# A vision tower with attention and 32 experts on one core: scores on half the array rows, scatters placed between transposes, two weight buffers loaded ahead

## The chip, the core and the metric

The kernel runs on one core of a Trainium2 chip. The core has a matmul engine (TensorE, PE in the rows; the loading of weights into its array is listed as PEld), a vector engine (VectorE, DVE), a scalar engine (ScalarE, ACT), a third elementwise engine (GpSimd, POOL) and a fifth one that only issues transfers (SyncE, SP). Each runs its own list of instructions in order; they wait for each other through semaphores. Data lies in SBUF (128 partitions) and, for matmul results, in eight PSUM banks. The metric is the time of one execution on the device in microseconds, the median of several.

## The reference

Sixteen images of 96 x 96 x 3 become 36 patches of 768 values each, and with a class token 37 tokens of 256. The patches are normalised and rounded to integers, the patch weights to three values. Then comes one attention block and one mixture of experts, both with a residual.

```
h = tokens(x)                                  # 16 x 37 x 256
a = layernorm(layernorm(h))
q, k = rope((a Wdq) Wuq), rope((a Wdkv) Wuk)   # 16 heads of 64
h = h + softmax(q k^T / 8) (a Wdkv) Wuv Wo
z = layernorm(h)
p = softmax over tokens of (z Wgate + bgate)   # 32 experts, each takes its 8 best tokens
m[e] = sum over the 8 tokens of p * z
o[e] = gelu(m[e] W1[e] + b1[e]) W2[e] + b2[e]  # W1: 256 x 1024, W2: 1024 x 256
h = h + scatter_add(p * o[e] to the 8 tokens)
```

All of it is 32-bit, but for the patch matmul. The weights of the experts are 64 MB and dominate the traffic.

## The kernel before

**Tiling.** Two images make a tile of 101 rows (37 tokens at partition 0, 37 at 64), eight tiles t = 0..7, in two halves of four tiles (eight images, HN = 296 tokens). Sixteen heads make eight pairs m.

**Attention, per half.** `up(half, m)` (L713) gives queries (u = 0) and keys (u = 1) of a pair of heads, each once for the cosine and once for the sine product. DVE multiplies the four banks by the tables (`rope_products`, L1209, a and b for queries and keys). POOL adds a and b (`rotate`, L345): queries into `q_rot`, keys into `k_bd`. `k_bd` is a padded form: for each pair of heads it holds two blocks of 296 columns, the first with the even head's keys on partitions 0 to 63 and zeros below, the second with the odd head's keys on partitions 64 to 127 and zeros above. So one matmul over 128 rows with 74 columns gives both heads' scores of an image (`scores`, L730, 16 matmuls a tile, banks 4 and 5 for pairs 0 to 3 and 4 to 7, a semaphore after each bank). The zeros are written by POOL (`zero_k`, L331, two memsets for each half, the first pair when the first patch tile is rounded, the second pair after the fifth rotation). In the second half DVE takes every other addition for the odd head (`rotate_second`, L1221). Then come DVE's `shift` (maximum and difference per bank), ACT's exponentials, DVE's `row_sums`, POOL's `normalise`, PE's `turn_probs`, and the products with values.

**The loop.** The second half's rotations are interleaved with the first half's scores: for t = 0 to 3 PE does `scores(t)`, `up(1, 2t+1)`, `turn_probs(t-1)`, `up(1, 2t+2)` (L891), DVE does `shift(t)`, `rope_products`, `row_sums(t)`, `rotate_second`, `rope_products` (L1368), and POOL `rotate`, `normalise(t)`, `residual`, `rotate` (L384). The scores of tiles 4 to 7 stand between the products of the first half (L901 to L913).

**Warm-up products.** `keep_warm(n, b)` (L644) issues n matmuls with the identity whose results nobody reads; 32-bit matmuls are listed as two records each.

**Experts.** Eight groups of four experts (`group`, PE, L1025): first product (W1, 256 rows in two parts c), GELU on ACT, eight transposes in two halves kk of four (L1064, DVE copies each half out), second product (W2, two halves kk, L1076), and DVE keeps the result in `o_sb`. Weights pass through a ring of ten buffers of 2 MB, four buffers a group (`load`, SP, L256). In groups 2 to 6 a buffer holds two experts whole, so that a product's first half needs both of its buffers; in groups 0, 1 and 7 a buffer holds one part of all four experts. Nine buffers are `w_ring`, of which the last NBUF - 1 - EARLY also hold the attention part's data (`scr`); the tenth is `r_z`. SP loads EARLY = 4 buffers at the start, behind the inputs, five more when the last scores are done (L281), the tenth when the attention sums are done (L288), and each later one when its buffer is free. The last buffer, 31, comes in two transfers.

**Scatter.** Results go to the tokens by matmuls with the selection weights, 16 of 256 columns each for all images, into banks 4 to 7. Groups 0 to 5 are moved into `o_all` by eight small transfers each from ACT (`move_out`, L1444, ahead of the next group's GELUs) and scattered together by `scatter_moved` (L992), which stands between the two halves of group 6's second product. Group 6 is scattered by `scatter_direct(0)` (L998), between the two halves of group 7's first product, and group 7 by `scatter_direct(1)` at the end; then DVE adds the residual and SP stores.

## Time and profile before

| what | value |
|---|---|
| runs | 310.35, 311.52, 312.35 us; median 311.52 us |
| profiled execution | 312.58 us, span from first to last instruction 310.8 us |
| mean granted clock of TensorE | 0.967 |
| PE busy | 268.2 us (86%), 2378 records |
| DVE, ACT, POOL busy | 144.5, 76.1, 69.7 us |
| DMA | 77.05 MB, mean 248 GB/s |
| chain that ended last | PE 47%, DVE 22%, DMA 16% |

Busy times of PE are of pipelined instructions whose ends are modelled, so a busy PE isn't a PE at its peak. A row of the chain or of a timeline is start, duration, engine, line, operation; "x8" joins eight records; what stands in square brackets is idle time of that engine just before, and what ended it. The patches and rotations take the first 77 us, the loop of scores and rotations goes to 99 us, the rest of attention and the router to 176 us, and the experts to the end.

### The profile page before, as it was taken

How to read it: one execution, taken by the hardware profiler on the slowest of the kernel's cores; microseconds unless marked ns; L12 is line 12 of the kernel's file. 1: busy time of each engine (PE TensorE's matmuls, PEld its weight loads, DVE VectorE, ACT ScalarE, POOL GpSimd, SP SyncE). 2: the span in 40 equal slices, each digit the busy share in tenths (PEclk: the TensorE clock that was granted, in tenths of full speed). 3: DMA queues.
4: the chain of work that ended last, by engine and by line, in shares of the span. 5: the costliest groups of instructions: out<-in, count | busy, mean ns of one | idle time of the engine just before them, and what ended most of it. 6: DMA issues, size and time to landing. Idle time of an engine off the chain costs nothing.

```text
span 310.8 us, 5760 instructions
## 1 busy us (share of the span) xinstructions
PE 268.2 (86%) x2378; PEld 165.3 (53%) x2378; DVE 144.5 (46%) x383; ACT 76.1 (24%) x148; POOL 69.7 (22%) x77
## 2 busy tenths in 40 slices
PE   0299889998999999999998989798898949959984
PEld 0298655575566766665566553544445335424352
DVE  4898988894999555248447310102111010310014
ACT  3528557113031434552220130110101010100000
POOL 4050337957899313103000200000000000000000
PEclk9999999999999969999999999999999987968999
DMA  7999970000000000999436089999999999999903
GB/s 215 391 331 400 407 288 0 2 0 3 1 2 2 0 2 0 363 389 419 201 121 244 7 336 422 404 413 407 400 417 393 412 402 421 401 409 407 353 8 120
DMA packets 16138, 77.05 MB, mean 248 GB/s; under 512 B 1840, under 2 KB 2768, under 8 KB 10736
## 3 DMA queue, kind: packets, MB, share of 16 engines
q1 hardware_dynamic: 15344, 76.28, 63.0%
q10 hardware_dynamic: 768, 0.39, 0.5%
q8 instruction: 19, 0.31, 0.4%
q14 instruction: 7, 0.06, 0.1%
HBM read 75.28 MB, written 0.92 MB: 245 GB/s over the span
## 4 chain that ended last, share of the span: by engine, by line
PE 47%; DVE 22%; DMA 16%; ACT 5%; ACTq 3%; issue 3%; SPq 3%; POOL 1%; DVEq 0%; POOLq 0%
DMA w_ring<-in_w 13%; PE bank L1076 8%; PE bank L787 6%; PE bank L726 4%; PE bank L778 4%; PE bank L989 4%; ACTq L1451 3%; PE bank L1045 3%; PE bank L801 3%; DVE w_ring L1217 3%; DMA tab<-in_tables 3%; PE bank L648 2%; PE bank L1064 2%; SPq L276 2%; PE bank L745 2%
## 5 line engine op out<-in xcount | busy, mean ns | idle before, releaser
L648 PEld LDWEIGHTS bank<-tab 128*128 128x128 f32 x340 | 41.9, 200 | 11.2 <-issue 10.2
L648 PE MATMUL bank<-tab 128*128 128x128 f32 x340 | 45.0, 288 | 2.3 <-DVE small L1148 1.6
L1428 DVE COPY r_p<-bank 128x512 f32<-128x512 f32 x16 | 11.1, 692 | 66.5 <-PE bank L1064 66.5
L1076 PE MATMUL bank<-w_ring,r_p 128*32 128x256 f32 x480 | 33.7, 423 | 6.0 <-DMA w_ring<-in_w 6.0
L633 ACT ACTIVATE r_p<-bank 128x512 f32<-128x512 f32 x16 | 8.9, 595 | 106.3 <-PE bank L1045 93.1
L1076 PEld LDWEIGHTS bank<-w_ring,r_p 128*32 128x32 f32 x480 | 17.3, 120 | 20.7 <-issue 12.8
L1045 PE MATMUL bank<-w_ring,r_pt 128*32 128x512 f32 x224 | 27.4, 595 | 0.7 <-DMA w_ring<-in_w 0.6
L1433 DVE COPY r_ot<-bank 128x256 f32<-128x256 f32 x8 | 3.4, 425 | 42.1 <-PE bank L1076 42.1
L1217 DVE TENSOR_TENSOR w_ring<-bank,tab 128x296 f32<-128x296 f32 x48 | 20.2, 458 | 5.8 <-PE bank L726 5.5
L726 PE MATMUL bank<-w_ring 128*64 128x296 f32 x128 | 19.4, 423 | 2.3 <-ACT ckv_dup L464 1.3
L787 PE MATMUL bank<-r_ot,r_av 128*128 128x296 f32 x64 | 20.0, 437 | 0.0
L726 PE MATMUL bank<-ckv_dup,w_ring 128*64 128x296 f32 x128 | 19.0, 415 | 0.0
L1064 PE MATMUL bank<-tab,r_p 128*128 128x128 f32 x64 | 11.1, 295 | 8.0 <-DVE r_p L1428 6.8
L1045 PEld LDWEIGHTS bank<-w_ring,r_pt 128*32 128x32 f32 x224 | 7.1, 109 | 18.9 <-issue 18.6
L955 PE MATMUL bank<-r_av 128*128 128x512 f32 x32 | 15.9, 618 | 0.0
L787 PEld LDWEIGHTS bank<-r_ot,r_av 128*128 128x128 f32 x64 | 10.9, 189 | 8.9 <-issue 5.8
L367 POOL TENSOR_TENSOR r_p<-r_p,small 101x592 f32<-101x592 f32 x8 | 10.6, 1328 | 19.7 <-DVE small L1246 19.6
L1064 PEld LDWEIGHTS bank<-tab,r_p 128*128 128x128 f32 x64 | 8.3, 193 | 10.4 <-DVE r_p L1428 8.3
L778 PE MATMUL bank<-r_pt,ckv_both 37*128 37x296 f32 x64 | 12.7, 498 | 1.2 <-ACT r_pt L488 1.0
L359 POOL TENSOR_TENSOR w_ring<-w_ring 64x296 f32<-64x296 f32 x16 | 13.3, 828 | 0.9
L726 PEld LDWEIGHTS bank<-ckv_dup,w_ring 128*64 128x64 f32 x128 | 9.1, 135 | 7.0 <-DVE r_ot L1217 0.3
L726 PEld LDWEIGHTS bank<-w_ring 128*64 128x64 f32 x128 | 7.9, 136 | 8.4 <-DVE r_ot L1217 2.1
(158 smaller groups left out, 388.4 us busy)
## 6 DMA issues: line engine op xcount, KB each, us to landing
w_ring<-in_w SPq DMA_DIRECT2D x28, 2048.0 KB, 24.1
r_z<-in_w SPq DMA_DIRECT2D x3, 2048.0 KB, 26.1
w_ring<-in_x SPq DMA_DIRECT2D x4, 672.0 KB, 10.7
w_ring<-in_w SPq DMA_DIRECT2D x2, 1024.0 KB, 20.9
w_ring<-in_wup SPq DMA_DIRECT2D x1, 1536.0 KB, 12.2
r_av<-in_wvo SPq DMA_DIRECT2D x1, 1536.0 KB, 19.0
out<-resid SPq DMA_DIRECT2D x4, 224.0 KB, 2.5
w_ring<-in_tokw SPq DMA_DIRECT2D x1, 768.0 KB, 8.5
```

What stands on the lines that cost most here:

```text
L359: pool.tensor_tensor(k_bd[half][p, m, i, :], rope_a[n % 2][p, 1, :], rope_b[n % 2][p, 1, :], ALU.add).then_inc(s_rot, 1)
L648: mm(bank[b][:, 0:128], ident[:, :], ident[:, :], start=True, stop=True)
L726: last = mm(bank[2 * u + j][64 * i:64 * i + 64, 0:HN], w[:, m, i, 32 * j:32 * j + 64], rhs, start=True, stop=True)
L778: mm(bank[par + 2 * (b % 2)][:, 0:HN], ckv_both[rows, b, :], pT[rows, :, b * S:(b + 1) * S], start=True, stop=True).then_inc(s_zz, 1)
L787: last = mm(bank[2 + c][:, 0:HN], wo_sb[:, m, c * 128:(c + 1) * 128], oT[:, m % 2, :], start=(m == 0), stop=(m == NM - 1))
L955: mm(bank[n][:, :], sel_sb[:, 128 * gr:128 * (gr + 1)], bias1[:, n * 512:(n + 1) * 512], start=True, stop=False, skip_group_check=True)
L989: return mm(bank[4 + t // 2][64 * i:64 * i + S, (t % 2) * D:(t % 2 + 1) * D], pm, o, start=start, stop=stop, skip_group_check=True)
L1045: last = mm(bank[n][32 * j:32 * j + 32, :], mT[:, c, GE * gr + j, :], w1_part(gr, c, j, n), start=False, stop=(c == 1), skip_group_check=True)
L1064: last = tr(bank[2][:, (k % 4) * 128:(k % 4 + 1) * 128], hg[:, k:HID:8], ident[:, :])
L1076: last = mm(bank[3][32 * j:32 * j + 32, 0:D], hT[:, k, 32 * j:32 * j + 32], w2_part(gr, k, j), start=False, stop=(k == 7), skip_group_chec ...
L1217: v.tensor_tensor(dst[:, u, :].rearrange("p (b s) -> p b s", b=HB), bank[2 * u + j][:, 0:HN].rearrange("p (b s) -> p b s", b=HB), table, A ...
L1428: v.tensor_copy(hT[:, 4 * k:4 * k + 4, :].rearrange("p k n -> p (k n)"), bank[2][:, :]).then_inc(s_the, 1)
```

## The change

The keys lose their padding. `q_rot` and `k_bd` become one tile `qk_rot` for each half, with queries and keys of a pair of heads next to each other, the even head on partitions 0 to 63 and the odd head on 64 to 127. Both `zero_k` calls and `rotate_second` go. `rotate` is one POOL addition of 592 columns. `scores` issues 32 matmuls a tile, each over 64 rows and with 37 columns, alternating between the row halves; the even heads go to bank 4, the odd ones to bank 5, and both semaphore counts come at the end. `shift` reads the new order.

EARLY is 2: two buffers are loaded at the start, seven after the last scores, and `scr` grows by 8192 columns, in which the tiles no longer share space with each other (but for `cq`, which lies on the patch weights). `ckv_dup` is zeroed by DVE at its start instead of by POOL.

`scatter_moved` moves ahead of group 6's second product: 6 matmuls behind the first half of the transposes, 10 behind the second. `scatter_direct(0)` moves behind group 7's first product: 6 matmuls in the place of the warm-up products, 4 behind the first half of the transposes, 6 behind the second.

```diff
-EARLY = 4
+EARLY = 2
...
-            def zero_k(half):
-                pool.wait_ge(s_xq, NT if half else 1)
-                pool.memset(k_bd[half][0:64, :, 1, :], 0.0).then_inc(s_kbz, 1)
...
-                pool.memset(k_bd[half][64:128, :, 0, :], 0.0).then_inc(s_kbz, 1)
...
-                pool.wait_ge(s_prod, 4 * n + 2)
-                pool.tensor_tensor(q_rot[half][:, m, :], rope_a[n % 2][:, 0, :], rope_b[n % 2][:, 0, :], ALU.add).then_inc(s_rot, 1)
                 pool.wait_ge(s_prod, 4 * n + 4)
-                for i in range(2 - half * (m % 2)):
...
-                    pool.tensor_tensor(k_bd[half][p, m, i, :], rope_a[n % 2][p, 1, :], rope_b[n % 2][p, 1, :],
-                                       ALU.add).then_inc(s_rot, 1)
+                pool.tensor_tensor(qk_rot[half][:, m, :, :], rope_a[n % 2], rope_b[n % 2], ALU.add).then_inc(s_rot, 1)
...
             def scores(t):
...
-                for g in range(2):
-                    for mq in range(4):
-                        for i in range(2):
...
-                            last = mm(bank[4 + g][64 * i:64 * i + S, mq * 2 * S:(mq + 1) * 2 * S],
-                                      q_rot[half][:, m, b * S:(b + 1) * S], k_bd[half][:, m, :, b * S:(b + 1) * S],
-                                      start=True, stop=True)
-                    last.then_inc(s_sc, 1)
+                for m in range(NM):
+                    for i in range(2):
+                        for par in range(2):
+                            b, p = 2 * (t % 4) + i, slice(64 * par, 64 * par + 64)
+                            last = mm(bank[4 + par][64 * i:64 * i + S, m * S:(m + 1) * S],
+                                      qk_rot[half][p, m, 0, b * S:(b + 1) * S], qk_rot[half][p, m, 1, b * S:(b + 1) * S],
                                       start=True, stop=True)
+                            if m == NM - 1 and i == 1:
+                                last.then_inc(s_sc, 1)
...
-                        if gr == 7:
-                            scatter_direct(0, stop=False)
                 if gr:
                     pe.wait_ge(s_oe, gr)
-                keep_warm(6, 3)
+                if gr == 7:
+                    scatter_direct(0, False, 0, 6)
+                else:
+                    keep_warm(6, 3)
...
                     last.then_inc(s_th, 1)
+                    if gr == 6:
+                        scatter_moved(6 * kk, (6, B)[kk])
+                    elif gr == 7:
+                        scatter_direct(0, False, (6, 10)[kk], (10, B)[kk])
...
-                    if kk == 0 and gr == 6:
-                        for k in range(2):
-                            pe.wait_ge(s_ob[k], 32 * GE * (NG // 2 - 1))
-                        pe.wait_ge(s_pml, 4)
-                        scatter_moved()
...
+            v.memset(ckv_dup[:, :], 0.0).then_inc(s_bank, 1)
...
-                dve.wait_ge(s_prod, 4 * n + 4)
-                v.tensor_tensor(k_bd[1][64:128, m, 1, :], rope_a[n % 2][64:128, 1, :],
-                                rope_b[n % 2][64:128, 1, :], ALU.add).then_inc(s_rotd, 1)
```

How PE's instructions stand in groups 6 and 7, before: the first product of group 6 (L1045), its warm-up products (L648), transposes (L1064), the bias row (L1066), the second product (L1076), the moved scatter (L989 that reads `r_lo`, which is `o_all`), then group 7 (L955 is its first bias).

```order
L1045 MATMUL bank<-w_ring,r_pt 32x512 x16
L648 MATMUL bank<-tab 128x128 x6
L1064 MATMUL bank<-tab,r_p 128x128 x8
L1066 MATMUL bank<-r_av 128x256
L1076 MATMUL bank<-w_ring,r_p 32x256 x16
L989 MATMUL bank<-r_lo,ckv_both 37x256 x16
L1076 MATMUL bank<-w_ring,r_p 32x256 x16
L955 MATMUL bank<-r_av 128x512 x2
L1045 MATMUL bank<-w_ring,r_pt 32x512 x8
L989 MATMUL bank<-r_ot,ckv_dup 37x256 x16
L1045 MATMUL bank<-r_z,r_pt 32x512 x8
L648 MATMUL bank<-tab 128x128 x6
```

The same place after the change, up to the last group of products (the lines are the changed file's: L1013 first product, L617 warm-up, L1033 transposes, L955 scatter, L1049 second product, L921 bias):

```order
L617 MATMUL bank<-tab 128x128 x6
L1033 MATMUL bank<-tab,r_p 128x128 x4
L955 MATMUL bank<-r_lo,ckv_both 37x256 x6
L1033 MATMUL bank<-tab,r_p 128x128 x4
L955 MATMUL bank<-r_lo,ckv_both 37x256 x10
L1039 MATMUL bank<-r_av 128x256
L1049 MATMUL bank<-w_ring,r_p 32x256 x32
L921 MATMUL bank<-r_av 128x512 x2
L1013 MATMUL bank<-w_ring,r_pt 32x512 x8
L1013 MATMUL bank<-r_z,r_pt 32x512 x8
L955 MATMUL bank<-r_ot,ckv_dup 37x256 x6
L1033 MATMUL bank<-tab,r_p 128x128 x4
```

Behind these rows stand 4 scatter matmuls, 4 transposes, 6 scatter matmuls and the last second product. Both scatters left the places between halves of products and stand between and behind the transposes; the two halves of each product are now adjacent.

POOL's list from the fourth rotation of the first half to its sixth, before (L353 queries, L359 keys, L333 and L337 the zeroing of the second half's padded keys):

```order
L353 TENSOR_TENSOR w_ring<-w_ring,r_ot 128x296
L359 TENSOR_TENSOR w_ring<-w_ring,r_ot 64x296 x2
L353 TENSOR_TENSOR w_ring<-w_ring 128x296
L359 TENSOR_TENSOR w_ring<-w_ring 64x296 x2
L333 MEMSET w_ring 64x8x296
L337 MEMSET w_ring 64x8x296
L353 TENSOR_TENSOR w_ring<-w_ring,r_ot 128x296
L359 TENSOR_TENSOR w_ring<-w_ring,r_ot 64x296 x2
```

And POOL's list from the fourth rotation on, after the change (L332 is the one addition, L351 the zeroing of the gaps in the probabilities):

```order
L332 TENSOR_TENSOR w_ring<-w_ring,r_ot 128x592
L332 TENSOR_TENSOR w_ring<-w_ring 128x592
L332 TENSOR_TENSOR w_ring<-w_ring,r_ot 128x592
L332 TENSOR_TENSOR w_ring<-w_ring 128x592
L351 MEMSET r_p 128x16x27
L332 TENSOR_TENSOR w_ring<-w_ring,r_ot 128x592
```

The memsets left the list, and each rotation is one instruction.

## Rows read from the trace of the kernel before

**Rows 1.** Chain of waits, last part: start us, duration us, what.
```profile
236.06 40.06 DMA w_ring<-in_w
...
279.89 4.30 PE bank L989 x32
...
289.83 3.58 PE bank L989 x32
```
**Rows 2.** Timeline of PE, groups 6 and 7.
```profile
276.25 3.64 PE L1076 MATMUL bank<-w_ring,r_p 128*32 128x256 f32 x32 [2.93 <-DMA w_ring<-in_w]
...
293.34 1.92 PE L1045 MATMUL bank<-r_z,r_pt 128*32 128x512 f32 x16
...
298.09 0.71 PE L1064 MATMUL bank<-tab,r_p 128*128 128x128 f32 x4 [0.85 <-DVE r_p L1428]
...
299.17 3.66 PE L1076 MATMUL bank<-w_ring,r_p 128*32 128x256 f32 x64
```
**Rows 3.** Line L274, the last half buffer: duration, start, time to landing.
```profile
L274 SPq DMA_DIRECT2D w_ring<-in_w x1: 4907/4907/4907, 277.5 to 277.5; - x1
...
DMA to landing us min/median/max: 19.5/19.5/19.5
```
**Rows 4.** Stretches: busy us of each engine, granted clock (PEclk), DMA share, GB/s.
```profile
109.00:110.00 1.00, 1.00 (x5) 0.60 (x4) 0.67 (x2) 0.43 (x2) 0.94 (x1) 0.50 0.00 0
...
274.00:276.00 2.00, 0.00 (x0) 0.00 (x0) 0.00 (x0) 0.00 (x0) 0.00 (x0) 0.62 1.00 401
```
**Rows 5.** Timelines of DVE, POOL, PE and ACT, 18 to 25 us.
```profile
18.04 2.63 DVE L1158 TENSOR_SCALAR w_ring<-w_ring,small 102x768 f32<-102x768 f32 x1
...
18.18 2.07 POOL L333 MEMSET w_ring<- 64x2368 f32 x1 [14.01 <-DVE r_pt L1161]
...
19.67 3.13 PE L648 MATMUL bank<-tab 128*128 128x128 f32 x26
23.15 0.44 PE L659 MATMUL bank<-ident_b,r_pt 102*128 102x102 bf16 x6 [0.35 <-DVE r_pt L1161]
...
24.83 0.94 ACT L429 ACTIVATE r_pt<-w_ring,tab 102x768 bf16<-102x768 f32 x1 [0.53 <-DVE w_ring L1167]
```
**Rows 6.** Timelines of DVE and PE, 61 to 69 us.
```profile
61.34 1.90 DVE L1112 TENSOR_SCALAR small<-small 101x8 int32<-101x8 int32 x1
...
62.22 4.73 PE L648 MATMUL bank<-tab 128*128 128x128 f32 x40
67.26 1.36 PE L685 MATMUL bank<-tab,r_z 101*128 101x101 f32 x8 [0.30 <-DVE r_z L1203]
68.97 1.22 PE L726 MATMUL bank<-w_ring 128*64 128x296 f32 x8 [0.35 <-DVE w_ring L1217]
```
**Rows 7.** Timeline of DVE at its start.
```profile
0.92 2.11 DVE L1121 MEMSET bank<- 128x512 f32 x4 [0.92 <-PEq L1512]
6.17 1.94 DVE L1131 TENSOR_REDUCE small<-w_ring 102x1 f32<-102x768 f32 x2 [3.14 <-DMA w_ring<-in_x]
```
**Rows 8.** Timeline of DVE in the loop, and the stretch around it (PE, PEld, DVE, ACT, POOL).
```profile
87.87 0.47 DVE L1225 TENSOR_TENSOR w_ring<-w_ring,r_ot 64x296 f32<-64x296 f32 x1
...
94.18 0.47 DVE L1225 TENSOR_TENSOR w_ring<-w_ring,r_ot 64x296 f32<-64x296 f32 x1
...
80.00:100.00 20.00, 19.03 (x221) 12.52 (x222) 19.50 (x48) 3.95 (x9) 19.23 (x23) 1.00 0.01 1
```
**Rows 9.** Timeline of PE: scores of tile 6, router products, and what follows each.
```profile
122.34 1.23 PE L745 MATMUL bank<-w_ring 128*37 128x74 f32 x32
123.40 0.67 PE L801 MATMUL bank<-r_z,r_av 128*64 128x296 f32 x4
...
150.34 0.52 PE L846 MATMUL bank<-ckv_dup,tab 128*32 128x37 f32 x32
150.78 0.72 PE L801 MATMUL bank<-r_z,r_av 128*64 128x296 f32 x4
```
**Rows 10.** The stretch from the last scores to the first freed buffer (DMA share last but one).
```profile
123.40:178.50 55.10, 51.75 (x390) 32.89 (x388) 28.07 (x109) 16.96 (x42) 5.86 (x5) 1.00 0.64 246
```

More of the change, by code:

```diff
@@ L226, in vit_tower @@
         BACK = (6, 7, 6, 7, 6, 7, 4, 5)
-        def rotated(n):
-            late = max(n + 1 - NM, 0)
-            return 3 * min(n + 1, NM) + 5 * (late // 2) + 3 * (late % 2)
-        def rotated_q(n):
-            return rotated(n - 1) + 1
         block = ctx.enter_context(nc.Block())
@@ L324, in _ @@
         def _(pool):
+            pool.memset(ones, 1.0).then_inc(s_pool0, 1)
+            pool.wait_ge(s_pool0, 1)
             pool.memset(resid[96:XROWS, :, :], 0.0).then_inc(s_rz, 1)
             pool.wait_ge(s_rz, 1)
-            pool.memset(ones, 1.0).then_inc(s_pool0, 1)
-            pool.memset(ckv_dup[:, :], 0.0).then_inc(s_pool0, 1)
-            def zero_k(half):
-                pool.wait_ge(s_xq, NT if half else 1)
-                pool.memset(k_bd[half][0:64, :, 1, :], 0.0).then_inc(s_kbz, 1)
-                pool.wait_ge(s_kbz, 2 * half + 1)
-                pool.memset(k_bd[half][64:128, :, 0, :], 0.0).then_inc(s_kbz, 1)
-                pool.wait_ge(s_kbz, 2 * half + 2)
             def residual(t):
@@ L731, in scores @@
                 half = t // 4
-                pe.wait_ge(s_rot, rotated((half + 1) * NM - 1))
-                if half:
-                    pe.wait_ge(s_rotd, NM // 2)
-                pe.wait_ge(s_kbz, 2 * half + 2)
+                pe.wait_ge(s_rot, (half + 1) * NM)
                 if t == 0:
@@ L990, in scatter, with scatter_moved, scatter_direct @@
                           start=start, stop=stop, skip_group_check=True)
-            def scatter_moved():
-                for b in range(B):
+            def scatter_moved(lo, hi):
+                for k in range(2):
+                    pe.wait_ge(s_ob[k], 32 * GE * (NG // 2 - 1))
+                pe.wait_ge(s_pml, 4)
+                for b in range(lo, hi):
                     scatter(b, pm_e[:, b, :], o_all[:, b % HB, :], b // 2 % 2 == 0, False)
-            def scatter_direct(g, stop):
+            def scatter_direct(g, stop, lo=0, hi=B):
                 pe.wait_ge(s_oe, NG - 1 + g)
-                for b in range(B):
+                for b in range(lo, hi):
                     last = scatter(b, pm_last[:, g, b, :], o_sb[:, g, :], False, stop)
@@ L1213, in rope_products @@
                     if n >= 2:
-                        dve.wait_ge(s_rot, rotated(n - 2) if u else rotated_q(n - 2))
+                        dve.wait_ge(s_rot, n - 1)
                     for j, (dst, table) in enumerate(((rope_a[n % 2], cos_v), (rope_b[n % 2], sin_v))):
```

45 lines of the change are left out of this document (15 added, 30 removed).

## The prediction, made before the changed kernel ran

> **What bounds the kernel now.** I read the chain of waits from its end first, then the PE timeline of the last stretch, then the stages before it. The chain says that from 236.06 us on a weight transfer sets the pace for 40.06 us [rows 1]; PE starts the second products of group 6 at 276.25 us, after 2.93 us without work, when the transfer has landed [rows 2]. From there no wait on a transfer is listed: the chain is PE work, in it two blocks of scatter products, 4.30 us at 279.89 and 3.58 us at 289.83 [rows 1]. So three things set the end: when the weight stream resumes after the attention part, how long it takes, and what PE still does behind it. The last half buffer was issued at 277.5 and landed 19.5 us later, at 297.0 [rows 3], but PE reaches the product that needs it only at about 302: the group that ends with it starts at 299.17 and takes 3.66 us [rows 2], and the half buffer feeds its last quarter. **The stream leaves room for an end of PE's products about 5 us earlier, no more.** An earlier attention part moves PE and stream together, because the stream resumes when group 0 frees its first buffer.
>
> **The scatters.** Landing times between 276.25 (buffer 27) and 297.0 (the end of buffer 31) are interpolated: 20.75 us for four buffers, 5.19 us each, so buffer 28 at 281.4, 29 at 286.6, 30 at 291.8. All in the old run's time.
> Group 6: the 32 records of the moved scatter go behind the two halves of the transposes. At the 3.58 us that the other 32 need [rows 1] they fill the 2.93 us before 276.25 and the 0.85 us that PE waits between two halves of transposes [rows 2] (the row is group 7's; group 6 has the same gap): 3.6 against 3.8 us, so they leave the path, and what stood behind them is 4.30 us earlier. Group 7's first half of products ended at 289.83, where the scatter began [rows 1]; less 4.30 that is 285.5, and the second half needs buffer 29 at 286.6. PE waits there at least 1.1 us. At full clock through group 6 it waits up to 2.9 us.
> From 286.6: the old run needed 5.83 us from the start of that half (293.34) to the last group of products (299.17) [rows 2]. Now 12 scatter records (12 x 0.112 = 1.34 us) take the place of 12 warm-up records, which costs nothing; 8 records (0.90) stand in the 0.85 us gap, +0.05; 12 more (1.34) stand where PE did not wait, +1.34. That makes 7.2 us: the last group starts at 293.8, its last quarter waits until 297.0 instead of starting at 296.5, and it ends at 297.9 instead of 302.83: a gain of 4.9 us. That is the upper bound.
> The lower one comes from the clock. In the stretch from 274 to 276 us, in PE's wait of 2.93 us, the granted clock was 0.62 on average [rows 4]; after that wait the same 32 records took 3.64 us that otherwise fill half of a 3.66 us block [rows 2]. If the wait at 286.6 costs the clock in the same way (1.2 instead of 2.4 GHz), the half block behind it loses 1.8 us and the scatter behind that part of its speed; I put 2.4 us for all. PE's own path, 297.4, becomes 299.8, and the gain 3.0. A wait of up to 2.9 us is nearest to the row of 2.93, so I take **3.0 us**, bounds 3.0 and 4.9. Nothing is gained if the rows that the moved scatter reads arrive late (a rival).
>
> **POOL's memsets and additions.** The zeroing of the padded keys goes (four memsets), and so do the two or three additions for each pair of heads, for one of 592 columns. The first two memsets run from 18.18 us; the DVE step beside them takes 2.63 us [rows 5], where its neighbours take 0.6, and the next one nearly as much; 3.8 us for both is the upper bound. But PE has warm-up products from 19.67 for 3.13 us, to 22.8, and its next transposes, at 23.15, had waited 0.35 us [rows 5]. What the fourth tile gains is set by ACT: its rounding at 24.83 waited 0.53 us for the DVE [rows 5], and without that wait it follows on the copy in front of it, which starts 0.35 us earlier with the transposes. Together **0.9 us**; lower bound 0.35.
> The second pair ran until 63.2: the DVE step at 61.34 took 1.90 us, where the like of it takes about 0.2. Three more behind it were stretched by some 0.5 us each beside POOL's additions; 3.3 us in all is the upper bound. Here PE has 40 warm-up records from 62.22 for 4.73 us, to 66.95; the transposes behind them waited 0.30 us, and the next products at 68.97 another 0.35 [rows 6]. So **0.65 us**, lower bound 0. The Trainium skill (SBUF — State Buffer, section SBUF: two separate sides) has VectorE and GpSimd share a port pair that one instruction holds until it is done, which would let one long addition hold the DVE longer than a short one; the 1.90 us that end with the memset fit it, and no run here shows the long addition.
> The memset of the doubled latents goes to the DVE's start, before the first patches land: 1616 columns at the rate of its four memsets of 512 (2.11 us) are 1.7 us, hidden in the 3.14 us that it waits there [rows 7]; without that cover it would cost 1.7.
>
> **The loop at 77 to 99 us.** One round is 6.31 us (87.87 to 94.18) and the DVE has no gap in it; the addition that leaves it is 0.47 us, with its issue 0.5. But from 80 to 100 us PE was busy 19.03 of 20 us, and POOL 19.23 [rows 8]. PE can give back 5% of 6.31, or 0.3 us a round, before it is the bound; POOL, with one addition in place of two or three, no longer is. Three rounds: **0.9 us**, bounds 0 and 2.0 (the addition counted four times). The DVE must now wait for all of a block of scores instead of its first half, about 0.1 us in the first round, which the next rounds hide behind the products.
>
> **The scores themselves.** 16 matmuls of 74 columns (32 records) take 1.06 us (122.34 to 123.40), 66 ns each. The new block has 32 of 37 columns on four quarters of the array. The nearest rows: the router's 16 matmuls of 37 columns on four column strips take 0.44 us (150.34 to 150.78) [rows 9], 27.5 ns each, so 32 take 0.88. That is 0.18 less than before; I keep 0.1 for each of the last four blocks, which lie on the chain, and have **0.4 us**. The upper bound of a block is 32 x 66 ns = 2.1 us, if halves of rows don't run side by side. The Trainium skill (TensorE: Matmul & The Clock Gate, section Wait — 56ns, not 53.3ns?) states that starts are never closer than about 25 ns, however few the columns. Per matmul the 27.5 ns agree with it; per record (64 x 25 ns) a block would be 1.6 us and the sum below 0.6 us.
>
> **Two buffers loaded early instead of four.** Two transfers more, 10.4 us, follow the last scores. Between 123.40 and 178.50 us the DMA engines were busy 0.64 of 55.1 us [rows 10], so 19.8 us were idle, and the tenth buffer has to wait for the attention sums in any case. Cost nothing, while that cover lasts; 10.4 us if it were gone.
>
> **Sum.** 3.0 + 0.9 + 0.65 + 0.9 + 0.4 = 5.85 us. The profiled run took 312.58 us (span 310.8 and 1.8 around it), 1.06 more than the median of 311.52. 312.58 - 5.85 = 306.7; on the footing of the median **305.7 us**.
>
> **Rivals.** (1) The clock stays up in the tail, and the half-speed stretch around 108 to 114 us [rows 4], not priced above, shrinks: 1.9 us more from the tail, up to 2 from there: 302 to 304. For it: group 6 has no wait left in front of it. Against: PE's wait in group 7 is as long as those that cost the clock.
> (2) The scores are slower than the router's: every 0.1 us on a block costs about 0.75 us (four rounds and four later blocks, the first partly hidden). By the page's 25 ns a record, 0.72 x 7.5 = 5.4 us go: 311. At 2.1 us a block, 1.22 x 7.5 = 9.2 us go: 314.9, slower than before. It decides from 0.88 + 0.78 = 1.66 us a block on. For it: twice the instructions for the same work. Against: strips run side by side in [rows 9].
> (3) The moved scatter waits for its rows. The last eight moves to o_all are issued by ACT just ahead of group 6's GELUs, and no row shows when they land. They now are wanted some 8 us earlier, with the second transposes and all of group 6 queued behind the wait. At worst the tail gains nothing: 308.7. Against: moves of 8 KB, and 1.1 to 2.9 us of slack before buffer 29.
> (4) The two postponed loads are not hidden: the stream starts group 0 late, up to 10.4 - 5.85 = 4.5 us slower, 316. It decides when idle time falls from 19.8 below 10.4 us.
>
> **Chances.** The forecast (304 to 308) 50 in 100; (1) 22; (2) 14, four of them at the far end; (3) 7; (4) 3; 4 for a mixture. What a measurement can tell is about 1%, 308.4 to 314.6 us: faster 0.79 (the forecast, (1), half of (3) and of the mixtures, and the mild part of (2)), same 0.14, slower 0.07. The range, 301.5 to 310.0, reaches down into (1) and up into the milder part of (2) and (3).
>
> **What would show it.** In the new profile: no scatter row behind 276 us (less the shift) in group 6, and a PE wait on a transfer between the two halves of group 7's first products; the last group of products waiting for the last half buffer, or else a clock of half around it; a block of scores near 0.9 us; rounds of 6.0 us with PE full; DVE steps of 0.6 us where 2.6 stood, with PE still starting its second transposes near 22.8; a DMA stream that resumes about 2.9 us earlier. Blocks of scores over 1.6 us, or a PE wait in group 6's transposes, would make it wrong.

## The result, and the profile after

The changed kernel takes **301.08 us** (median of 4 executions, 300.29 to 301.96) against 311.94 for the kernel before in the same series: ratio 0.966, 95% interval 0.961 to 0.971. It is faster, as forecast, by 10.9 us instead of 5.85, and 0.4 us below the range. The two profiled executions are 312.58 us and 301.85 us (span 299.8 and 2.05 around it).

Where the time went, by the start of the same piece of PE work in both profiles (us):

| piece of work | before | after | gained up to here | gained since the row above |
|---|---|---|---|---|
| first block of scores | 76.28 | 74.66 | 1.62 | 1.62 |
| last block of scores | 122.34 | 116.25 | 6.09 | 4.47 |
| first products of group 0 | 176.56 | 170.10 | 6.46 | 0.37 |
| last second products, group 7 | 299.17 | 288.09 | 11.08 | 4.62 |

First the start, answering [rows 5] and [rows 6]: timelines of PE, DVE and POOL (start us, duration us, engine, line, operation, tiles, shapes, number of records, idle time ahead and what ended it).
```profile
18.46 0.67 DVE L1128 TENSOR_SCALAR w_ring<-w_ring,small 102x768 f32<-102x768 f32 x1
...
20.54 0.43 PE L628 MATMUL bank<-ident_b,r_pt 102*128 102x102 bf16 x6
...
25.81 0.44 PE L628 MATMUL bank<-ident_b,r_pt 102*128 102x102 bf16 x6
...
60.82 1.44 POOL L332 TENSOR_TENSOR w_ring<-w_ring,r_ot 128x592 f32<-128x592 f32 x1 [2.44 <-DVE r_ot L1187]
...
60.99 1.30 DVE L1080 TENSOR_SCALAR small<-small 101x8 int32<-101x8 int32 x1
...
66.47 0.86 PE L654 MATMUL bank<-tab,r_z 101*128 101x101 f32 x8
67.26 1.22 PE L695 MATMUL bank<-w_ring 128*64 128x296 f32 x8
```
The DVE step that took 2.63 us takes 0.67. PE's second-half transposes at 66.47 and the products at 67.26 wait for nothing; both had waited. The step of 1.90 us is now 1.30 and ends with POOL's addition (60.82 + 1.44).

The loop and the scores, answering [rows 8] and [rows 9]: DVE and PE.
```profile
74.66 0.80 PE L710 MATMUL bank<-w_ring 64*37 64x37 f32 x64
...
87.13 0.46 DVE L1196 TENSOR_REDUCE small<-bank 101x8 f32<-101x296 f32 x1
...
93.07 0.46 DVE L1196 TENSOR_REDUCE small<-bank 101x8 f32<-101x296 f32 x1
...
92.19 0.80 PE L710 MATMUL bank<-w_ring 64*37 64x37 f32 x64
...
80.00:100.00 20.00, 19.49 (x387) 12.97 (x384) 17.11 (x43) 4.42 (x9) 16.62 (x16) 1.00 0.01 2
...
107.00:110.00 3.00, 2.98 (x77) 1.84 (x76) 2.57 (x6) 0.79 (x3) 0.00 (x0) 1.00 0.02 5
...
116.25 0.80 PE L710 MATMUL bank<-w_ring 64*37 64x37 f32 x64
116.97 0.72 PE L767 MATMUL bank<-r_z,r_av 128*64 128x296 f32 x4
```
A round takes 5.94 us (87.13 to 93.07; 6.31 before) and PE is the full engine: 19.49 of 20 us, the DVE 17.11. A block of scores takes 0.72 us (116.25 to 116.97) where it took 1.06. And from 107 to 110 us the granted clock is 1.00, where before it fell to 0.50 [rows 4].

The tail, answering [rows 1] to [rows 3]: PE, the line of the last half buffer, and the stretch with the wait in group 7.
```profile
267.83 2.36 PE L955 MATMUL bank<-r_lo,ckv_both 128*37 128x256 f32 x20
...
270.74 3.66 PE L1049 MATMUL bank<-w_ring,r_p 128*32 128x256 f32 x64
...
276.25 1.92 PE L1013 MATMUL bank<-w_ring,r_pt 128*32 128x512 f32 x16
280.49 1.92 PE L1013 MATMUL bank<-r_z,r_pt 128*32 128x512 f32 x16 [2.31 <-DMA r_z<-in_w]
...
288.09 3.71 PE L1049 MATMUL bank<-w_ring,r_p 128*32 128x256 f32 x64
...
278.00:282.00 4.00, 1.69 (x20) 0.42 (x16) 0.00 (x0) 0.38 (x1) 0.00 (x0) 1.00 1.03 409
...
L264 SPq DMA_DIRECT2D w_ring<-in_w x1: 4922/4922/4922, 271.6 to 271.6; - x1
...
DMA to landing us min/median/max: 19.0/19.0/19.0
```
Group 6 has no wait for a buffer left ahead of its second products, the one long wait for a buffer is where the forecast put it, between the halves of group 7's first products, and behind it the clock is 1.00 all the same. The last half buffer lands at 271.6 + 19.0 = 290.6 us. The last products, started at 288.09, hardly wait for it: the load of their weights stands still for 0.32 us, and the block takes 3.71 us where it took 3.66 [rows 2]. The chain of waits ends in transfers up to 280.49 us:
```profile
215.20 31.13 DMA w_ring<-in_w
246.33 34.11 DMA r_z<-in_w
280.49 1.92 PE bank L1013 x16
```

### The profile page after: what moved, and what is told of

It is laid out like the page before. It is cut to its first block, busy times and chain, and to the rows that moved or that the text cites. A ratio compares the mean times of both kernels' runs of the same rounds, so it can differ in the third digit from the quotient of the medians.

```text
span 299.8 us, 6195 instructions
## 1 busy us (share of the span) xinstructions
PE 259.0 (86%) x2622; PEld 158.2 (53%) x2622; DVE 137.4 (46%) x380; ACT 76.1 (25%) x148; POOL 46.7 (16%) x44
## 3 DMA queue, kind: packets, MB, share of 16 engines
q1 hardware_dynamic: 15344, 76.28, 65.8%
## 4 chain that ended last, share of the span: by engine, by line
PE 54%; DMA 25%; DVE 11%; ACT 4%; issue 2%; ACTq 2%; SPq 1%; POOL 0%; DVEq 0%; POOLq 0%
DMA r_z<-in_w 11%; DMA w_ring<-in_w 10%; PE bank L695 10%; PE bank L617 7%; PE bank L753 6%; PE bank L1049 5%; PE bank L1013 4%; PE bank L767 3%; DMA tab<-in_tables 3%; PE bank L744 3%; PE bank L955 3%; ACTq L1413 2%; PE bank L1033 2%; PE bank L725 2%; PE bank L710 2%
## 5 line engine op out<-in xcount | busy, mean ns | idle before, releaser
L617 PEld LDWEIGHTS bank<-tab 128*128 128x128 f32 x328 | 41.2, 203 | 10.1 <-issue 9.3
L617 PE MATMUL bank<-tab 128*128 128x128 f32 x328 | 44.2, 291 | 2.1 <-DVE small L1118 1.6
L1390 DVE COPY r_p<-bank 128x512 f32<-128x512 f32 x16 | 11.1, 692 | 68.2 <-PE bank L1033 68.2
L1049 PE MATMUL bank<-w_ring,r_p 128*32 128x256 f32 x480 | 30.9, 397 | 2.7 <-DMA w_ring<-in_w 2.7
L1013 PE MATMUL bank<-w_ring,r_pt 128*32 128x512 f32 x224 | 27.4, 595 | 1.6 <-DMA w_ring<-in_w 1.5
L1049 PEld LDWEIGHTS bank<-w_ring,r_p 128*32 128x32 f32 x480 | 16.3, 114 | 16.0 <-issue 6.8
L1013 PEld LDWEIGHTS bank<-w_ring,r_pt 128*32 128x32 f32 x224 | 7.3, 109 | 19.6 <-issue 19.3
L1033 PE MATMUL bank<-tab,r_p 128*128 128x128 f32 x64 | 11.2, 297 | 6.6 <-DVE r_p L1390 5.4
L921 PE MATMUL bank<-r_av 128*128 128x512 f32 x32 | 15.9, 618 | 0.0
L753 PEld LDWEIGHTS bank<-r_ot,r_av 128*128 128x128 f32 x64 | 10.9, 189 | 8.9 <-issue 5.8
L332 POOL TENSOR_TENSOR w_ring<-w_ring 128x592 f32<-128x592 f32 x8 | 11.9, 1488 | 18.6 <-DVE w_ring L1187 18.6
L1033 PEld LDWEIGHTS bank<-tab,r_p 128*128 128x128 f32 x64 | 8.3, 194 | 9.9 <-DVE r_p L1390 7.0
L332 POOL TENSOR_TENSOR w_ring<-w_ring,r_ot 128x592 f32<-128x592 f32 x8 | 11.5, 1444 | 10.8 <-DVE r_ot L1187 10.8
L744 PE MATMUL bank<-r_pt,ckv_both 37*128 37x296 f32 x64 | 11.2, 436 | 1.5 <-ACT r_pt L457 1.0
L339 POOL TENSOR_TENSOR r_p<-r_p,small 101x592 f32<-101x592 f32 x8 | 9.6, 1197 | 16.6 <-DVE small L1209 16.6
## 6 DMA issues: line engine op xcount, KB each, us to landing
r_av<-in_wvo SPq DMA_DIRECT2D x1, 1536.0 KB, 19.8
```

Of the source, the lines that this page charges most:

```text
L332: pool.tensor_tensor(qk_rot[half][:, m, :, :], rope_a[n % 2], rope_b[n % 2], ALU.add).then_inc(s_rot, 1)
L339: pool.tensor_tensor(p, p, ssum[0:ROWS, t % 2, :].unsqueeze(2).broadcast_to([ROWS, H, S]), ALU.mult).then_inc(s_pn, 1)
L617: mm(bank[b][:, 0:128], ident[:, :], ident[:, :], start=True, stop=True)
L744: mm(bank[par + 2 * (b % 2)][:, 0:HN], ckv_both[rows, b, :], pT[rows, :, b * S:(b + 1) * S], start=True, stop=True).then_inc(s_zz, 1)
L753: last = mm(bank[2 + c][:, 0:HN], wo_sb[:, m, c * 128:(c + 1) * 128], oT[:, m % 2, :], start=(m == 0), stop=(m == NM - 1))
L921: mm(bank[n][:, :], sel_sb[:, 128 * gr:128 * (gr + 1)], bias1[:, n * 512:(n + 1) * 512], start=True, stop=False, skip_group_check=True)
```

## Experiments

Ratios are to the kernel before, with 95% intervals; "clock" is the granted clock of a stretch or, where said so, its mean over an execution.

**The scatters alone.** The kernel before, with the scatter edits of the change and nothing else.
```diff
-                        if gr == 7:
-                            scatter_direct(0, stop=False)
...
+                if gr == 7:
+                    scatter_direct(0, False, 0, 6)
...
+                    if gr == 6:
+                        scatter_moved(6 * kk, (6, B)[kk])
+                    elif gr == 7:
+                        scatter_direct(0, False, (6, 10)[kk], (10, B)[kk])
...
-                        scatter_moved()
```

> The kernel before, with nothing but the new places of the scatter products. Theory: the tail's share of the change is 4.6 us (the second products of group 7 moved by 11.1 us between the two profiles, the first products of group 0 by 6.5). The weight stream resumes where it did, its last half buffer lands at about 297.0 us of the run, and PE ends about 1.2 us behind it instead of 5.8: 4.6 us faster, ratio 0.985. Rival, the forecast's own step: PE's wait between the halves of group 7's first products (it stands at about 286 us here) brings the granted clock to half, and the gain is 3.0 us, ratio 0.990, with a clock below 0.7 in the 3 us behind that wait.

Measured: 308.05 us, ratio 0.988 (0.984 to 0.993), 3.7 us.
```profile
285.64 1.92 PE L1047 MATMUL bank<-r_z,r_pt 128*32 128x512 f32 x16 [2.04 <-DMA r_z<-in_w]
...
296.56 1.07 PE L1083 MATMUL bank<-w_ring,r_p 128*32 128x256 f32 x16 [0.52 <-DMA w_ring<-in_w]
```
In the profile PE waits 2.04 us between the halves of group 7, the clock from 282 to 296 us is 1.00, and the last products wait 0.52 us for the last half buffer. The forecast's step, half clock behind that wait, does not happen in this profile either. From group 0's first products to the last scatter the profile is 4.5 us shorter than the one before (122.34 against 126.88). The timings alone don't choose between the two theories: the interval (2.3 to 5.1 us) holds both.

**The attention part alone.** The changed kernel with the scatters at the old places.
```diff
+                        if gr == 7:
+                            scatter_direct(0, stop=False)
...
+                    if kk == 0 and gr == 6:
...
+                        scatter_moved()
```


> The changed kernel with the scatter products back at their old places. Theory: the attention part's share is 6.4 us, of it about 2.5 us because PE stays at full clock where it ran at half speed before (107 to 114 us). Then this run is 6.4 us faster than before, ratio 0.979, the first products of group 0 start near 170.1 us, and the clock is 1.00 from 95 to 115 us. Rival: the clock there had nothing to do with the new scores and additions, it falls again in this run, and the gain is about 4 us, ratio 0.987.

Measured: 304.61 us, ratio 0.979 (0.973 to 0.984), 6.7 us; group 0 begins at 169.32 us and the clock is 1.00 from 96 to 116 us. The theory holds in the profile, and the timings fit it. In this run PE waits 2.96 us ahead of group 6's second products, and there the clock falls to 0.50.

**Filling the waits ahead of the half-speed stretch.** The kernel before, with 6 warm-up products in and ahead of the first half's values; then with 2 only.
```diff
             turn_probs(3)
+            pe.wait_ge(s_prod, 8 * NM)
+            keep_warm(2, 2)
             for b in range(HB):
                 values(0, b)
+                if b < 4:
+                    keep_warm(1, 7)
```


> The kernel before, with 2 warm-up products (128x128) ahead of the values of the first half and one behind each of its first four products, where PE waits for ACT and for the DVE. Theory: the half-speed stretch of 107 to 114 us costs 2 to 2.5 us because PE had waits just ahead of it; with the waits filled the clock stays 1.00 there and the run is about 2 us faster, ratio 0.993, although PE does 6 products (1.4 us at full clock) more. Rival: the waits ahead are not what lets the clock fall; it falls all the same, and the run is 0 to 1 us slower.

Measured: 312.75 us, ratio 1.004 (1.000 to 1.008). The clock is 1.00 from 96 to 116 us in the profile, but the four products between the values cost what the clock gives: the values took 7.8 us, more than the 7.4 of the profile before. So the clock is up and nothing is gained. Further on the profile has a wait with 7.6 us of unbroken work ahead of it, and the clock falls to 0.50 behind it all the same (these 32 records take 3.64 us elsewhere):
```profile
264.44 5.34 PE L1049 MATMUL bank<-w_ring,r_pt 128*32 128x512 f32 x32 [2.76 <-DMA w_ring<-in_w]
```
The second version leaves them out (only the upper two added lines):

> The kernel before, with 2 warm-up products only, in the 0.51 us that PE waits ahead of the first values at 104 us. They cost nothing there. Theory: the waits ahead of and in the values together let the clock fall at 107 to 110 us; with the longest of them filled it stays up in most executions, the mean clock rises by about 0.011 and the time falls by 2 us, ratio 0.993. Rival: it falls all the same, ratio 1.00.

Measured: 312.94 us, ratio 1.001 (0.997 to 1.004): the rival's value, not the theory's. The profiled execution, though, kept the clock and so has its price:
```profile
76.90 1.20 PE L745 MATMUL bank<-w_ring 128*37 128x74 f32 x32
...
95.19 1.19 PE L745 MATMUL bank<-w_ring 128*37 128x74 f32 x32
...
120.73 1.23 PE L745 MATMUL bank<-w_ring 128*37 128x74 f32 x32
...
110.00:114.00 4.00, 3.98 (x48) 2.63 (x49) 3.01 (x7) 1.12 (x4) 0.89 (x1) 1.00 0.00 0
```
From the first to the last block of scores it takes 43.83 us at full clock; the profile before took 46.06 with the half-speed stretch, 2.23 us more. Two other profiles with the old attention part and half speed there (the scatters alone, and the warm-up products in group 6) took 45.37 and 45.43, 1.5 to 1.6 us more, so 2.2 is the top of what the stretch costs. But the timings don't show a gain: the mean clock of ten executions rose from 0.973 to 0.977 only, and in the profiled one the two half-speed stretches of the tail (252 to 260 and 273 to 280 us) were there. Two products in one wait do not keep the clock reliably, and what the old attention part would take if they did is not measured.

**Warm-up products in group 6's wait.** The kernel before, ahead of the bias product.
```diff
+                if gr == 6:
+                    keep_warm(10, 3)
                 mm(bank[3][:, 0:D], sel_sb[:, 128 * gr:128 * (gr + 1)], bias2, start=True, ...
```


> The kernel before, with 10 warm-up products (2.3 us at full clock) behind the transposes of group 6, in the 2.93 us that PE waits there for a weight buffer [rows 2]. The old places of the scatters stay. Theory: the half clock behind that wait costs 1.8 us (the 32 records of 276.25 us took 3.64 us where full clock needs 1.83), and PE's work sets the end from there: 1.8 us faster, ratio 0.994, clock 1.00 from 274 to 282 us. Rival: the clock falls anyway or the stream, not PE, sets the next start, which takes the gain back: no difference.

Measured: 310.59 us, ratio 0.994 (0.990 to 0.998); the 32 records behind the wait take 1.93 us, the clock is 1.00 from 270 to 296 us. The theory holds: about 1.9 us (0.5 to 3.2 by the interval) can be had in the tail without moving a scatter.

**The memsets back.** The changed kernel, with POOL's four memsets of 64x2368 onto columns that nothing reads.
```diff
+            zero_spare(0)
             for t in range(4):
                 residual(t)
             for m in range(NM):
                 rotate(0, m)
+                if m == 4:
+                    zero_spare(1)
```


> The changed kernel with POOL's two pairs of memsets back, at the places where they stood, now onto columns that nothing reads. Theory: between the profiles before and after, the first block of scores came 1.6 us earlier, and the memsets (with DVE steps of 2.63 and 1.90 us beside them) are what it came from: here it starts near 76.1 us instead of 74.3 to 74.7, and the run is 1.6 us slower than the changed kernel, ratio to before 0.970. Rival: the longer additions of GpSimd and the one addition in place of two made that difference; then the first block of scores stays at 74.7 us or earlier, ratio 0.966 or lower.

Measured: 303.68 us, ratio 0.972 (0.964 to 0.979); the first scores begin at 76.08 us. In the eight profiles without the memsets they begin at 73.58 to 74.75 us, 74.2 on average. DVE steps of 2.39 and 2.50 us are back beside the first pair, and one of 2.06 beside the second. This execution happened to start early; from the first transposes of the patches (19.20 us) to the first scores it takes 56.88 us, where the changed kernel takes 54.12, so the memsets cost 2.8 us there. The profile bears the theory out; the timings alone don't, as their interval also holds the rival's 0.966.

**The DVE's addition back.** The changed kernel, with 64x296 added once a round.
```diff
                 row_sums(t)
+                n = NM + 2 * t + 1
+                dve.wait_ge(s_prod, 4 * n + 4)
+                v.tensor_tensor(scr[64:128, 18688 + 296 * t:18688 + 296 * (t + 1)], rope_a[n % 2][64:128, 1, :],
+                                rope_b[n % 2][64:128, 1, :], ALU.add)
```


> The changed kernel with the addition of 64x296 that the DVE did once a round put back, onto columns that nothing reads. Theory: with the addition gone PE is the bound of a round (5.93 us, DVE waits 0.17 us in it), so 0.47 us of DVE work and its issue bring a round to about 6.25 us, 1.0 to 1.3 us for four, ratio to before 0.969 to 0.970; PE gets its waits in the rounds back. If these waits are what let the clock fall behind the rounds, the granted clock is half somewhere between 104 and 116 us, and 1.5 to 2.5 us more go, ratio 0.976. Rival: the loop's gain was POOL's (one long addition for two or three); the rounds stay at 5.9 us and the ratio at 0.966.

Measured: 306.88 us, ratio 0.983 (0.978 to 0.989), 5.3 us slower than the changed kernel by the two ratios. POOL and DVE in one round:
```profile
78.30 1.44 POOL L332 TENSOR_TENSOR w_ring<-w_ring,r_ot 128x592 f32<-128x592 f32 x1 [1.70 <-DVE r_ot L1187]
...
79.21 0.85 DVE L1337 TENSOR_TENSOR w_ring<-w_ring,r_ot 64x296 f32<-64x296 f32 x1
...
110.00:114.00 4.00, 4.00 (x74) 2.37 (x74) 2.26 (x6) 1.18 (x3) 0.00 (x0) 0.50 0.00 0
```
The addition takes 0.85 us instead of the 0.47 of [rows 8] and ends 0.3 us after POOL's long one (79.74 us). Rounds grow to 6.68 us (scores at 79.69 and 86.37), 0.75 each where 0.3 was expected, and the clock is half from about 107.6 to 114.4 us. So removing the DVE's addition was not a detail beside the merged one: begun while the long addition runs, the short one costs more than it did before.

**The halves of the rows one after the other.** The changed kernel, same products, other order.
```diff
-                for m in range(NM):
-                    for i in range(2):
-                        for par in range(2):
+                for par in range(2):
+                    for m in range(NM):
+                        for i in range(2):
```


> The changed kernel with the same 32 score products of a block in another order: all of the lower 64 array rows first, then all of the upper 64, instead of in turn. Theory: a block takes 0.73 us because the two halves of the rows work side by side; one after the other it takes about twice as long, 1.4 us, 0.7 us more on each of about 7.5 blocks on the path: 5 us slower than the changed kernel, ratio 0.982. Rival: the starts of products set the 22.8 ns of each, whatever their place; then a block stays at 0.73 us and the ratio at 0.966.

Measured: 307.47 us, ratio 0.985 (0.979 to 0.991). A block takes 1.17 us instead of 0.73:
```profile
86.46 1.24 PE L710 MATMUL bank<-w_ring 64*37 64x37 f32 x64
87.63 1.22 PE L695 MATMUL bank<-w_ring 128*64 128x296 f32 x8
...
92.83 1.24 PE L710 MATMUL bank<-w_ring 64*37 64x37 f32 x64
```
So the place of a product counts, not only its start: side by side saves 0.44 us a block, less than the 0.7 expected. The rounds are 6.37 us, 0.44 more as well, and the clock is half from about 108.5 to 115.3 us here too. From the first to the last block of scores it takes 47.24 us, 5.65 more than the changed kernel: 3.1 for seven longer blocks, the rest beside the half-speed stretch.

**A later buffer in group 7.** The changed kernel, one more transfer of 0.39 MB ahead of that buffer.
```diff
+                if q == 29:
+                    sp.dma_start(r_av[:, 2304:3072], w1[0:1, 0:128, 0:768].rearrange("e p h -> (e p) h")).then_inc(s_extra, 16)
                 load(q)
```


> The changed kernel with one more transfer (128x768, 0.39 MB, into columns that are free by then) ahead of the weight buffer for the second half of group 7's first products, so that this buffer and all behind it land 0.95 us later. PE's wait between the two halves becomes about 3.2 us instead of 2.31. Theory: whether the clock falls in this wait decides over the tail. Waits of 2.69 us and more (before the second products of groups 5 and 6) were followed by half clock, those of 2.31 and 2.04 us were not. So here the granted clock is half for some us behind the wait, and the run is 0.95 us (the transfer) and 1 to 2 us (the clock) slower than the changed kernel, ratio to before 0.973 to 0.976. Rival: the clock stays because of the work ahead of the wait, however long that is; then only the transfer counts, ratio 0.969.

Measured: 302.78 us, ratio 0.970 (0.964 to 0.976).
```profile
248.37 0.60 PE L1043 MATMUL bank<-r_av 128*128 128x256 f32 x2
250.37 4.91 PE L1053 MATMUL bank<-w_ring,r_p 128*32 128x256 f32 x56 [1.40 <-DMA w_ring<-in_w]
...
282.78 1.92 PE L1017 MATMUL bank<-r_z,r_pt 128*32 128x512 f32 x16 [3.38 <-DMA r_z<-in_w]
...
282.00:284.00 2.00, 1.22 (x12) 0.42 (x16) 0.00 (x0) 0.09 (x1) 0.00 (x0) 1.00 1.03 409
284.00:286.00 2.00, 2.00 (x20) 0.63 (x12) 0.00 (x0) 1.11 (x2) 0.00 (x0) 1.00 1.02 395
```
My theory of the wait's length falls, and the time is the rival's. A wait of 3.38 us, longer than any that had cost the clock in the profiles until then, kept it; one of 1.40 us in the same profile (ahead of the second products of group 5) lost it, 0.61 and 0.54 in the four us behind. What differs is the work ahead: the wait of 3.38 follows on 12 us of unbroken PE work (266.99 to 279.40); the one of 1.40 began 1.2 us after another of 1.21. The waits of 2.93 [rows 2] and of 2.96 (the attention part alone) followed on one of 0.85. But the rival is not shown to be the whole rule: waits of 2.76 us (the waits filled, above) and 2.85 us (no buffer loaded ahead, below) lost the clock though 7.6 us of unbroken work stood ahead, and waits of 1.48 and 1.08 us in the same two profiles kept it with one of 0.85 and 1.21 close ahead. Length alone does not decide; what does stays open.

**No buffer loaded ahead.** The changed kernel with one number changed.
```diff
-EARLY = 2
+EARLY = 0
```

> The changed kernel with no weight buffer loaded ahead of the attention part instead of 2, so that two transfers more (10.4 us) follow the last scores. In the profile of the changed kernel the DMA engines moved the postponed buffers from 117 us on, were then nearly idle from 160 to 170 us (0.39 of that stretch busy) and resumed at 172. The forecast's step: such loads cost nothing while that idle time covers them, so the ratio stays at 0.966. Rival: the bias and selection rows, issued at 152.6 us behind the buffers, now land behind them, at about 166 us or later, where PE wants them at 162.4; then PE waits some 4 to 5 us there and the ratio is 0.980 to 0.983.

Measured: 310.91 us, ratio 0.995 (0.992 to 0.998), 9.6 us slower than the changed kernel run beside it (301.35 us, below).
```profile
161.49 0.52 PE L812 MATMUL bank<-ckv_dup,tab 128*32 128x37 f32 x32
170.16 1.22 PE L921 MATMUL bank<-r_av 128*128 128x512 f32 x1 [8.15 <-DMA r_av<-in_pick]
```
PE waits 8.15 us for the bias and selection rows, which are issued behind the buffers, and the clock is half behind this wait (to about 173 us). The rival holds, at twice its price.

**Fewer warm-up products.** The changed kernel with 5 instead of 9 ahead of the fifth block of scores and 2 in the wait ahead of the values; and **the changed kernel once more**, beside it.
```diff
-            keep_warm(9, 7)
+            keep_warm(5, 7)
             scores(4)
             turn_probs(3)
+            pe.wait_ge(s_prod, 8 * NM)
+            keep_warm(2, 2)
```


> The changed kernel with 5 warm-up products instead of 9 ahead of the fifth block of scores (its keys are there at 97.9 us of the profile, the 9 products end at 98.75) and 2 in the wait of 0.51 us ahead of the first values. Theory: the values start 0.4 us earlier (the probabilities of the block before set them then), and as PE has no more waits there the clock stays: 0.4 us faster than the changed kernel, ratio 0.965. Rival: fewer warm-up products let the clock fall in the values in more executions than the two others save: 1 to 2 us slower, ratio 0.970.

> The changed kernel itself once more, beside the others on this chip, for the spread of its mean clock. Theory: half of the difference to the kernel before is clock. Over 32 executions of the kernel before, the time follows the mean granted clock by about 2.2 us for each 0.01; the changed kernel's mean clock is 0.98 to 0.99 against 0.973, worth 2 to 4.4 us, and the rest, 6.5 to 7 us, is there at equal clock. Rival: the clock is a matter of the single execution, not of the kernel; then more executions of the changed kernel give a mean clock of about 0.973 as well, and a ratio near 0.978.

Measured: 300.41 us, ratio 0.963 (0.959 to 0.967), and 301.35 us, ratio 0.967 (0.962 to 0.973). The version with fewer warm-up products is the fastest here, 0.9 us, but the intervals overlap: same or a little faster, and the theory's 0.4 us can't be told from that. Its mean clock was 0.994 in all 6 executions; the changed kernel's was 0.971 to 0.994. Over ten executions of the changed kernel the mean clock is 0.988 and the time 301.9 us; over 55 of the kernel before 0.973 and 312.5 us, where time falls by 2.1 us for 0.01 of clock (a straight line through the 55). Read at 0.988 the line gives 309.5: so 3.0 of the 10.6 us go with the clock and 7.6 are there at equal clock. The rival (a clock of 0.973, ratio 0.978) falls, and the theory's half was too much. The line is an estimate; it doesn't show that the clock alone makes the difference along it.

## Why the prediction fell short, step by step

Three steps of the sum failed. It cut the scatters from 4.9 to 3.0 us for a half clock behind PE's wait in group 7, and the clock stayed at 1.00: 4.6 us. It put the half-speed stretch at 107 to 114 us at nothing, and that stretch was gone: up to 2.2 us. And it allowed 0.4 us for the shorter scores, which gave 1.85.

| step | forecast | measured | by |
|---|---|---|---|
| memsets and additions ahead of the loop | 1.55 | 1.62 | the first scores |
| loop, first to fourth block of scores | 0.9 | 0.76 | 18.29 us (with 2 warm-up products, full clock) against 17.53 |
| scores from the fourth block on | 0.4 | 1.85 | 25.54 against 24.06 us to the last block, and 0.37 behind |
| half-speed stretch, 107 to 114 us | 0 | 2.2 | 46.06 against 43.83 us |
| scatters | 3.0 | 4.6 | last products less group 0 |
| sum | 5.85 | 11.1 (10.7 in the times of the two profiled executions) | |

**What bounds the kernel: right.** The stream leaves room for about 5 us and no more; 4.6 were used. With the scatters alone PE waits 0.52 us for the last half buffer; with the whole change the block that needs it is 0.05 us longer than one that doesn't wait.

**The scatters: mechanism right, the clock wrong.** The move was worked out to 4.9 us and then cut to 3.0 by the sentence "If the wait at 286.6 costs the clock in the same way". It did not: 2.31, 2.04 and 3.38 us of waiting there all kept full clock. The choice took the row that was nearest in length. The rows of 274 to 276 us had a second wait just ahead of them, in group 6 as in group 7 [rows 2]:
```profile
272.18 0.71 PE L1064 MATMUL bank<-tab,r_p 128*128 128x128 f32 x4 [0.85 <-DVE r_p L1428]
```
The new wait has none: 12 us of unbroken work stand ahead of it. That this is the reason is argued and not shown, since two waits behind 7.6 us of unbroken work lost the clock.

**The half-speed stretch: left at zero.** It stood in [rows 4] and was named in rival (1), but no term of the sum asked why it was there. Seven profiles with the new attention part and the short loop show half speed around 107 us in one (107 to 110.5 us, in the run with the later buffer, where it cost 1.6 us); the three profiles with the old part and its waits unfilled all do, from 107.2, 111.0 and 109.7 us; both with a lengthened loop do, to 114 or 115 us. So, as far as these few profiles tell, the stretch goes with the kernel and with chance. What of the change keeps the clock isn't settled: with the halves apart PE had hardly a gap in its rounds and still lost it. The Trainium skill (TensorE: Matmul & The Clock Gate, section What's actually happening) says that the place where the clock rises at a kernel's start differs from run to run of one kernel. The fall here does likewise: the attention part is the same in those three kernels, and the clock falls at three places.

**Memsets: the sum right by luck.** From the first to the fourth tile's transposes the eight profiles without memsets take 5.27 or 5.28 us, the five of the old attention part 5.78 to 6.73, 6.22 on average: 0.95 us, as forecast (0.9). From there to the first scores it is 48.82 to 48.87 us against 50.44 to 50.46:
```profile
25.82 0.44 PE L659 MATMUL bank<-ident_b,r_pt 102*128 102x102 bf16 x6 [0.40 <-ACT r_pt L429]
...
76.28 1.19 PE L745 MATMUL bank<-w_ring 128*37 128x74 f32 x32
```
That is 1.6 us where 0.65 stood. With the memsets back it is 49.92, so 1.1 of it is the second pair; the other 0.5 goes with the merged additions or another part of the change and was not taken apart. The pair of profiles shows 1.62 and not 2.6 because the changed execution began 1.14 us later (first transposes at 20.54, 19.40 before). Over all profiles the first scores come 2.1 us earlier (76.3 and 74.2 on average). What sets the start is not shown; the memset of the doubled latents took 1.41 us there, and DVE still waited 1.46 for the patches behind it, as forecast. The Trainium skill (SBUF — State Buffer, section SBUF: two separate sides) has the port pair held for a whole instruction: the 1.30 us that end with POOL's 1.44 and the 0.85 that end behind another 1.44 agree. The long addition does hold the DVE longer, but the DVE's part that met it is gone.

**Loop: right in the bound, wrong in the slack.** PE is the bound, as said, and the rounds are 5.93 us (forecast 6.0). But the forecast took PE's slack of 5% from a stretch of 20 us that includes a wait behind the loop (98 to 100 us, PE busy 1.27 of 2.00). Within a round (81.94 to 88.25 us) PE was already busy 6.19 of 6.31 us, so taking work off the DVE could give back 0.1 us and not 0.3. The rounds fell by 0.38 us, and 0.33 of it is the shorter block of scores; with the halves apart a block was 0.44 us longer again and the rounds were 6.37.

**Scores: the term that was most under-sized.** "I keep 0.1 for each" stood for 0.33, and only four blocks were counted: five (from the fourth on, the last one seen behind it) make 1.7 of the 1.85 us, and the rounds live on it too. The router's 27.5 ns a product became 22.8 (32 in 0.73 us) on four quarters in turn. Rival (2) by the page falls: the Trainium skill (TensorE: Matmul & The Clock Gate, section Wait — 56ns, not 53.3ns?) has starts no closer than about 25 ns, and here 32 products of two records each start 22.8 ns apart, 11.4 a record. That section and the measurement differ, and the measurement decides.

**EARLY = 2 costs nothing: right, with a wrong margin.** The forecast measured its cover in idle time of the DMA engines, 19.8 us against 10.4. But the bias and selection rows stand behind the buffers: the selection rows were issued at 153.4 us and landed 6.7 us later, at 160.1, where PE wants them at 162.36. The margin was 2.3 us, not 9.4, and two buffers more cost 9.6.

**Rivals.** (1) came, in both of its halves, and the range of 302 to 304 us that it was given was too high by the scores. (2) was refuted. Of (3) there may be a trace: the moved scatter starts at 265.76 us after 0.98 us without work, which the profile puts down to nothing it shows, and group 7's wait for its buffer takes it up. (4) did not come with two buffers ahead; with none the loss came, by the small rows instead of the stream.

## What to carry to other kernels

A stretch at half clock in the profile of before is a term of the sum with a price, even if the change doesn't aim at it: every change to the work ahead of it can bring the clock back or take it away. Don't cost a new wait by the nearest length: waits of one length kept the clock and lost it here, so give both values their own case, and look at what stands ahead of the wait in the rows that you compare it with. The cover of a postponed load ends not where the DMA engines run out of idle time but at the first small transfer that is queued behind it and wanted soon.

## What the runs showed of the hardware that was not expected

- A PE wait of 3.38 us behind 12 us of unbroken work was followed by full clock (2.4 GHz), one of 1.40 us that began 1.2 us after another of 1.21 by half (1.2 GHz). Every wait of 2.6 to 3.3 us in these profiles that had another of 0.85 to 1.21 close ahead was followed by half; so were two of 2.76 and 2.85 behind 7.6 us of unbroken work.
- 32 fp32 products of 64 rows by 37 columns take 0.73 us on four quarters of the array in turn and 1.17 us with the row halves one after the other.
- A DVE addition of 64x296 took 0.47 us in the kernel before, and 0.85 where it began while a GpSimd addition of 1.44 was running; it ended 0.3 us behind that one.
- The mean granted clock of one kernel differs from execution to execution (0.962 to 0.989 in 55 of the kernel before), and its time with it, by 2.1 us for 0.01.
